# Layer 3's four-bit experts: two multiplications per batch on GpSimd, a new order of steps, rows normed during the context attention

## The diff under test

`L3Ffn.order` is written anew. Quantizing a unit is split into the steps scales (VectorE), range (the multiplication by the inverse scale, now on GpSimd, started at a signal from the rounding of the unit before), round (VectorE) and values (GpSimd, then the turn, the copy and, for hidden units, the down projection). The rows of the first seven batches are normed in the context attention (`CrossL3`), statistics on VectorE and the normed row on GpSimd; the last batch's row is normed in this stage. The diff, cut to its core:

```diff
+class CrossL3(Cross):
+
+
+    def __init__(self, k):
+        super().__init__(k, "l3x")
+        self.row_stats = Region(k.mem, k.small.at + 112, 16).take(16, parts=S)
+
+    def order(self):
+        for step in super().order():
+            yield step
+            kind, b, i = step
+            if kind == "turn4" and b and i == (3, 2):
+                yield "row", b - 1, 0
+
+    def dve_more(self, step, b, i, u):
+        s, V = self.s, self.nc.vector
+        if step == "row":
+            V.wait_ge(*s.y_read(b + 1))
+            if b:
+                V.wait_ge(*s.cn_ready(b))
+            norm_row_stats(self.k, b, self.row_stats, s.ctx_stat)
+        else:
+            super().dve_more(step, b, i, u)
+
+    def pool_more(self, step, b, i, u):
+        s = self.s
+        if step == "row":
+            norm_row(self.k, b, self.row_stats, s.ctx_stat(b + 1), s.ctx_rstd).then_inc(*s.cn_ready.up())
+        else:
+            super().pool_more(step, b, i, u)
+
+
...
-def four_bit_scales(k, src, gs, sc):
+def four_bit_rows(k):
+
+    return k.xnT.rearrange("p k b s -> p (k b s)").bitcast(BF16)[:, 0:2 * KD * HT].rearrange(
+        "p (i k n) -> p i k n", i=2, k=KD)
+
+
+def norm_row_stats(k, b, st, signal):
+
+    s, V = k.s, k.nc.vector
+    V.bn_stats(st[:, 0:6], k.x[:, b, :]).then_inc(*s.vstep.up())
+    V.wait_ge(*s.vstep.now())
+    V.memset(st[:, 10:11], 0.0)
+    V.bn_aggr(st[:, 6:8], st[:, 0:6]).then_inc(*s.vstep.up())
+    V.wait_ge(*s.vstep.now())
+    V.tensor_scalar(st[:, 8:9], st[:, 7:8], EPS, None, ALU.add).then_inc(*signal.up())
+
+
+def norm_row(k, b, st, after, signal):
+
+    G = k.nc.gpsimd
+    G.wait_ge(*after)
+    G.tensor_tensor(st[:, 9:10], st[:, 8:9], k.minus_half[0:S, :], ALU.pow).then_inc(*signal.up())
+    G.wait_ge(*signal.now())
+    return G.tensor_scalar(k.row_norms[:, b, :], k.x[:, b, :], st[:, 6:7], st[:, 9:10], ALU.subtract, ALU.mult)
+
+
+def four_bit_range(k, src, y, sc):
+
+    b3 = lambda a: a.rearrange("p (n k) -> p n k", k=16)
+    return k.nc.gpsimd.tensor_tensor(b3(y), b3(src), sc[:, 2].unsqueeze(2).broadcast_to([y.shape[0], sc.shape[2], 16]),
+                                     ALU.mult)
+
+
+def four_bit_rounded(k, y, t, signal):
+
+    c = Chain(k)
+    c.ts(y, y, 6.0, -6.0, ALU.min, ALU.max)
+    c.ts(t.bitcast(I32), y.bitcast(I32), 0x7F800000, None, ALU.bitwise_and)
+    c.ts(t, t, 1.0, 1.5 * 2.0 ** 22, ALU.max, ALU.mult, signal)
+    c.tt(y, y, t, ALU.add)
+
+
+def four_bit_values(k, values, y, sc):
+
+    b3 = lambda a: a.rearrange("p (n k) -> p n k", k=16)
+    return k.nc.gpsimd.tensor_tensor(b3(values), b3(y),
+                                     sc[:, 1].unsqueeze(2).broadcast_to([y.shape[0], sc.shape[2], 16]), ALU.mult)
+
+
+def four_bit_scales(k, src, gs, sc, signal=None):
 
...
     HID = 1024
+    UNITS = (("rows", 0), ("rows", 1)) + tuple(("hidden", b) for b in range(B))
 
...
     def order(self):
 
-        yield "norms", 0
-        yield "rows", 0
-        yield "norms", 1
+        N, U = len(self.UNITS), self.UNITS
+        yield "scales", 0
+        yield "range", 0
+        yield "norm", B - 1
+        yield "scales", 1
+        yield "round", 0
+        yield "range", 1
+        yield "values", 0
+        yield "round", 1
         yield "gate", 0
-        for b in range(B):
-            yield "hidden", b
-            if b + 1 < B:
-                yield "gate", b + 1
-            if b:
-                yield "sum", b - 1
-            yield "down", b
-            if b == 0:
-                yield "rows", 1
-        yield "sum", B - 1
-
-    def nth(self, step, i):
-
-        return [x for x in self.order() if x[0] in ("rows", "hidden")].index((step, i))
+        yield "scales", 2
+        yield "values", 1
+        yield "range", 2
+        for m in range(2, N + 2):
+            if 3 <= m <= N:
+                yield "values", m - 1
+            if m + 1 < N:
+                yield "gate", U[m + 1][1]
+            if m >= 4:
+                yield "sum", U[m - 2][1]
+            if m + 1 < N:
+                yield "scales", m + 1
+            if m < N:
+                yield "round", m
+            if m + 1 < N:
+                yield "range", m + 1
+
+    def rows_of(self, n):
+        kind, i = self.UNITS[n]
+        if kind == "rows":
+            half = self.k.row_norms[:, i * HALF:(i + 1) * HALF, :]
+            return half.rearrange("p b d -> p (b d)"), self.w["s_in"][0:S, 0:1]
+        return self.hids[:, i % 2, :], self.w["s_in"][0:S, 1:2]
 
...
     def dve(self):
-        k, s, V, st, w = self.k, self.s, self.nc.vector, self.k.stats4, self.w
+        k, s, V, st = self.k, self.s, self.nc.vector, self.k.stats
         V.tensor_copy(self.ident16, k.ident).then_inc(*s.wq_ready.up())
         for step, i in self.order():
-            if step == "norms":
-                if i:
-                    V.wait_ge(*s.vstep.now())
-                for j in range(HALF):
-                    V.bn_stats(st[:, j, 0:6], k.x[:, i * HALF + j, :]).then_inc(*s.vstep.up())
-                V.wait_ge(*s.vstep.now())
-                V.memset(st[:, 0, 10:11], 0.0).then_inc(*s.vstep.up())
-                for j in range(HALF):
-                    V.bn_aggr(st[:, j, 6:8], st[:, j, 0:6]).then_inc(*s.vstep.up())
-                V.wait_ge(*s.vstep.now())
-                V.tensor_scalar(st[:, :, 8], st[:, :, 7], EPS, None, ALU.add).then_inc(*s.stat_ready.up())
-            elif step == "rows":
-                V.wait_ge(*s.rstd_ready(i + 1))
-                for j in range(HALF):
-                    V.tensor_scalar(self.xn[:, j, :], k.x[:, i * HALF + j, :], st[:, j, 6:7], st[:, j, 9:10],
-                                    ALU.subtract, ALU.mult).then_inc(*s.vstep.up())
-                self.dve_four(self.nth(step, i), self.xn.rearrange("p b d -> p (b d)"), w["s_in"][0:S, 0:1])
+            if step == "norm":
+                norm_row_stats(k, i, st, s.stat_ready)
             elif step == "gate":
                 V.wait_ge(*s.silu_ready(i + 1))
                 V.scalar_tensor_tensor(
                     out=self.hids[:, i % 2, :].rearrange("p (h n) -> p h n", h=2), in0=k.banks[0:S, 2:4, :],
                     scalar=self.inv[0:S, 1:2], in1=self.sg.rearrange("p (h n) -> p h n", h=2), op0=ALU.mult,
                     op1=ALU.mult).then_inc(*s.hid_ready.up())
-            elif step == "hidden":
-                V.wait_ge(*s.hid_ready(i + 1))
-                self.dve_four(self.nth(step, i), self.hids[:, i % 2, :], w["s_in"][0:S, 1:2])
+            elif step == "scales":
+                kind, b = self.UNITS[i]
+                if kind == "hidden":
+                    V.wait_ge(*s.hid_ready(b + 1))
+                elif b:
+                    V.wait_ge(*s.xn_ready(1))
+                if i >= 3:
+                    V.wait_ge(*s.quant_ready(i - 2))
+                src, gs = self.rows_of(i)
+                four_bit_scales(k, src, gs, self.sc[i % 3], s.scales_ready)
+            elif step == "round":
+                V.wait_ge(*s.ranged(i + 1))
+                four_bit_rounded(k, self.y[i % 2], self.t, s.steps_ready)
+                V.wait_ge(*s.vstep.now())
+                V.tensor_tensor(self.y[i % 2], self.y[i % 2], self.t, ALU.subtract).then_inc(*s.sums_ready.up())
             elif step == "sum":
                 V.wait_ge(*s.down_full(i + 1))
                 V.scalar_tensor_tensor(out=k.x[:, i, :], in0=k.bank(6 + i % 2, S, D), scalar=self.inv[0:S, 2:3],
                                        in1=k.x[:, i, :], op0=ALU.mult, op1=ALU.add).then_inc(*s.y_read.up())
 
-    def dve_four(self, n, src, gs):
-        k, s, V = self.k, self.s, self.nc.vector
-        y, t, sc = self.y[n % 2], self.t[n % 2], self.sc[n % 2]
-        if n >= 2:
-            V.wait_ge(*s.quant_ready(n - 1))
-        four_bit_scales(k, src, gs, sc)
-        four_bit_sums(k, src, y, t, sc)
-        V.wait_ge(*s.vstep.now())
-        V.tensor_tensor(y, y, t, ALU.subtract).then_inc(*s.sums_ready.up())
-
     def pool(self):
-        k, s, G, st = self.k, self.s, self.nc.gpsimd, self.k.stats4
-        b3 = lambda a: a.rearrange("p (n k) -> p n k", k=16)
-        n = 0
+        k, s, G = self.k, self.s, self.nc.gpsimd
         for step, i in self.order():
-            if step == "norms":
-                norm_half_pool(k, i)
-            elif step in ("rows", "hidden"):
-                y, sc = self.y[n % 2], self.sc[n % 2]
-                G.wait_ge(*s.sums_ready(n + 1))
-                if n >= 2:
-                    G.wait_ge(*s.tp16_full(n - 1))
-                G.tensor_tensor(b3(self.values[n % 2]), b3(y), sc[:, 1].unsqueeze(2).broadcast_to([S, self.HID // 16, 16]),
-                                ALU.mult).then_inc(*s.quant_ready.up())
-                n += 1
+            if step == "norm":
+                norm_row(k, i, k.stats, s.stat_ready(1), s.rstd_ready).then_inc(*s.xn_ready.up())
+            elif step == "range":
+                G.wait_ge(*s.scales_ready(i + 1))
```

(71 more changed lines are left out.)

## The program it belongs to

```python
x = x + _L3_xattn_ref(_layernorm(x, axis=-1), ctx_512, ...)
x = x + _L3_ffn_ref(_layernorm(x, axis=-1), gate_w, up_w, down_w, s_in, s_in_down)

def fake_quant_nvfp4(x, global_scale):
    xb = x.reshape(sh[:-1] + (sh[-1] // BLOCK, BLOCK))          # BLOCK = 16
    amax = jnp.max(jnp.abs(xb), axis=-1, keepdims=True)
    sc = jnp.clip(amax / FP4_MAX * global_scale, 0.0, FP8_MAX)
    sc8 = sc.astype(jnp.float8_e4m3fn).astype(jnp.float32)
    dq = sc8 / global_scale
    safe_dq = jnp.where(dq == 0.0, 1.0, dq)
    a = jnp.clip(jnp.abs(xb) / safe_dq, 0.0, FP4_MAX)
    q = jnp.sign(xb) * _FP4_VALS[jnp.digitize(a, _FP4_MIDS)]
    return (q * dq).reshape(sh)

gate_out = nvfp4_linear(x, gate_w, s_in[0])                     # 256 -> 1024
up_out = nvfp4_linear(x, up_w, s_in[0])
hidden = jax.nn.silu(gate_out) * up_out
return nvfp4_linear(hidden, down_w, s_in_down[0])               # 1024 -> 256
```

## Where the time went without the edit

| what | before |
|---|---|
| time, median of 3 runs (lowest to highest) | 2450.63 us (2449.22 to 2451.55) |
| the profiled execution's own time | 2450.79 us |
| its span in the profile | 2449.5 us |
| TensorE busy | 2032.2 us (83%) |
| VectorE busy | 1405.0 us (57%) |
| GpSimd busy | 404.5 us (17%) |
| 2372 to 2438 us, in the last stage: VectorE busy of 66.00 us | 62.90 us |
| the same stretch: TensorE, GpSimd busy | 32.23 us, 10.05 us |
| the same stretch: mean granted TensorE clock | 0.63 |

### One profiled run, no edit

How to read it: one execution, slowest core, us unless ns; L and a number is a source line. 1 busy time by engine, 2 the same in 40 slices (tenths; PEclk the granted TensorE clock), 3 DMA queues, 4 the chain that set the end, 5 groups by cost and what they waited for, 6 DMA issues and landing times.

```text
span 2449.5 us, 56299 instructions
## 1 busy us (share of the span) xinstructions
PE 2032.2 (83%) x22720; PEld 1480.4 (60%) x22720; DVE 1405.0 (57%) x3825; ACT 849.7 (35%) x2970; POOL 404.5 (17%) x670
## 2 busy tenths in 40 slices
PE   7888888887997799899996878899899998789634
PEld 3777777775656566556785655566554545556422
DVE  5677777654525578653653632777353211678787
ACT  2233333333315566320332531666211111256411
POOL 3111111121201100010333521332000000300011
PEclk9655555699998899899997998999999999789856
DMA  3000000100400000300002000000030000000000
GB/s 129 3 4 4 4 4 4 73 1 7 166 0 2 7 11 11 130 1 22 1 1 123 1 1 7 8 11 4 1 143 0 1 0 1 1 17 11 1 0 16
DMA packets 7744, 57.13 MB, mean 23 GB/s; under 512 B 760, under 2 KB 5216, under 8 KB 5728
## 3 DMA queue, kind: packets, MB, share of 16 engines
q1 hardware_dynamic: 7488, 53.54, 5.7%
HBM read 52.62 MB, written 0.92 MB: 22 GB/s over the span
## 4 chain that ended last, share of the span: by engine, by line
PE 68%; DVE 13%; issue 11%; POOL 4%; ACT 4%; DMA 1%; POOLq 0%; DVEq 0%; ACTq 0%; SPq 0%
PE banks L259 40%; PE banks L1319 13%; PE banks L264 7%; PE banks L908 2%; PE banks L934 2%; ACT memory L1494 2%; DVE memory L1218 1%; PE banks L1466 1%; DVE memory L795 1%; ACT memory L956 1%; DVE memory L994 1%; DVE memory L1421 1%; DVE memory L1510 1%; DVE memory L1002 1%; DVE memory L785 1%
## 5 line engine op out<-in xcount | busy, mean ns | idle before, releaser
L259 PE MATMUL banks<-memory 128*112 128x256 f32 (+7 forms) x4192 | 1137.3, 428 | 81.8 <-ACT memory L1628 15.3
L259 PEld LDWEIGHTS banks<-memory 128*128 128x128 f32 (+3 forms) x4192 | 710.5, 197 | 413.3 <-issue 254.5
L264 PE MATMUL banks<-memory 112*125 112x112 f32 (+3 forms) x2000 | 310.1, 288 | 153.4 <-DVE memory L795 92.3
L264 PEld LDWEIGHTS banks<-memory 112*125 112x125 f32 (+3 forms) x2000 | 240.3, 173 | 270.4 <-issue 138.5
L1319 PE MATMUL banks<-memory 128*128 128x8 bf16 (+2 forms) x10752 | 305.9, 174 | 75.5 <-DVE memory L1421 74.1
L1319 PEld LDWEIGHTS banks<-memory 128*128 128x128 bf16 x10752 | 295.0, 104 | 87.1 <-DVE memory L1421 85.0
L956 ACT ACTIVATE memory<-banks,memory 112x375 f32<-112x375 f32 x384 | 215.4, 579 | 25.9 <-DVE memory L994 25.7
L994 DVE TENSOR_REDUCE memory<-banks 112x2 f32<-112x750 f32 x192 | 171.0, 933 | 49.6 <-PE banks L908 47.7
L1002 DVE COPY memory<-banks 125x448 f32<-125x448 f32 x192 | 116.5, 618 | 13.3 <-PE banks L264 9.0
L1343 ACT ACTIVATE memory<-memory 128x64 f32<-128x64 f32 x224 | 57.4, 256 | 171.4 <-DVE memory L1404 171.4
L1368 POOL TENSOR_SCALAR memory<-memory 128x16 f32<-128x16 f32 x224 | 60.1, 268 | 343.1 <-DVE memory L1421 343.1
(11 more groups left out here) (233 smaller groups left out, 2282.9 us busy)
## 6 DMA issues: line engine op xcount, KB each, us to landing
memory<-in_l2x SPq DMA_DIRECT2D x1, 7680.0 KB, 21.6
memory<-in_l2f SPq DMA_DIRECT2D x1, 7168.0 KB, 19.7
memory<-in_l1f SPq DMA_DIRECT2D x1, 4617.0 KB, 14.0
memory<-in_ctxT SPq DMA_DIRECT2D x24, 187.5 KB
memory<-in_l0a SPq DMA_DIRECT2D x1, 4224.0 KB, 16.2
memory<-in_l2f SPq DMA_DIRECT2D x1, 4096.0 KB, 12.5
memory<-in_l3f SPq DMA_DIRECT2D x1, 3073.0 KB, 21.7
memory<-in_l2a SPq DMA_DIRECT2D x1, 3072.0 KB, 18.2
```

The lines of the kernel that those rows point to most:

```text
L259: ins = self.nc.tensor.matmul(out, weights[i], acts[i], start=i == 0, stop=i == n - 1)
L264: return self.nc.tensor.transpose(out, in_, self.ident[0:n, 0:n])
```

## On the chip

New time over old: 1.0277, so slower.

The kernel became slower: 2516.95 us, the median of four runs (2512.11 to 2525.18), against 2449.93 us of the kernel before (four runs). The ratio is 1.0277, with a 95% interval of 1.0247 to 1.0307. The profiled execution took 2525.18 us (span 2523.8 us), the slowest of the four, so its stretches add up to some 8 us more than the median.

What follows compares the result with a forecast made beforehand. VectorE was taken to set the last stage's pace, with its hidden waits opened by the new order. Six longer periods (+53 us), start and end (-13) and context attention statistics (+1) gave +41 us: 2491 us, range 2478 to 2502.

Steps and rivals of the forecast that it cites:

- The direction: Whole kernel: it was forecast to become slower, 2491 us, with a chance of 0.92 for slower.
- the rows in the context attention: Context attention: the added statistics were put at perhaps 1 us in all.
- the period of the last stage: Last stage, between gate products: about 20.1 us instead of 11.28, with 10.05 us of VectorE work and 10.1 of idling.
- The order on TensorE: Last stage: values step, turn and down projection precede the next gate, so VectorE idles some 10.1 us that was hidden.
- the cycle: Last stage, gate products of batches 2 to 7: six longer periods, 6 x 8.8 = +53 us.
- The start and the end of the stage: Last stage: 13 us saved, with norms off VectorE's path and second-half rows rounded during the wait for first gates.
- The clock: TensorE: its clock may rise within the longer bursts and give some time back; no size given.

## Review

### Why the prediction was wrong

The direction and the main cause were right, the size was not: 2491 us was forecast, with a range up to 2502, and 2516.95 us measured, 26 us more. Three terms of the sum were too small, by the experiments and the profiles: the rows in the context attention (1 us forecast, 13.7 measured), the period of the last stage (53 us in six periods, 61 measured) and the end of that stage (nothing forecast, 6.8 us measured). No one of them alone explains the miss. The profile is of the slowest of the four runs, so the last two may be somewhat large.

**The order on TensorE: right.** The prediction said that the new list puts a unit's turn and down projection ahead of the projections that VectorE needs next, so that a serial chain of about 10.1 us opens between a rounding and the gate product. The trace shows that chain, with 9.4 to 10.5 us of idle VectorE ahead of each gate product from batch 2 on. This is the main cause of the measured outcome: with the gate put back ahead of the values step (GpSimd's multiplication with the turn, the copy and the down projection behind it) the kernel took 2458.49 us against 2447.15 of the kernel before, so the order alone accounts for some 56 of the 67.0 us lost.

**The rows in the context attention: the term that failed most.** The prediction put the statistics and normed rows at "perhaps 1 us", without a reason from a row. Added alone to the kernel before, they cost 13.7 us (2460.87 against 2447.15 us). In their place they delayed VectorE's next norm, and TensorE's wait for it rose from 1.24 to 1.74 us in each batch; in the changed kernel a batch at the full granted clock took 19.55 instead of 19.05 us. At the end they delayed a copy on GpSimd, for which TensorE waited 2.28 us. Some 8 of the 13.7 us went with the granted clock, 0.98 in this stretch before and 0.91 with the rows alone. With the same rows put right after the sum that makes them, where VectorE idled, the kernel took 2448.48 against 2449.11 us: no loss that can be seen. Spare time on an engine was not the question; what stood behind the inserted work was.

**The period: 20.1 us forecast, 21.5 measured** (128.73 us over six periods, from the gate product of batch 1 to that of batch 7). The wait in it was sized well, 9.95 us on average for 10.1; VectorE's work was not, 11.5 us for 10.05. The prediction took the range multiplication (by the inverse scale) as gone from VectorE, with 1.23 us saved. But GpSimd did it beside VectorE's addition and subtraction, and the subtraction grew from 1.22 to 2.83 us: the saving was taken back, and VectorE's work in a period is 0.2 us above the 11.28 us that the whole period took before. With that multiplication moved to where VectorE waits, the subtraction took 1.22 us again, though the kernel still took 2511.34 us. Over six periods the forecast of the cycle was +53 us and the trace gives 6 x (21.46 - 11.28) = +61 us.

The Trainium skill has the rule for this on the page "SBUF — State Buffer", in "Who interferes with whom": "A DVE instruction with two SBUF inputs contends with a GpSimd instruction that reads SBUF", and the one that comes second waits for the whole of the first. The trace agrees: 2.90 us for GpSimd's 1.93 and 2.84 us for VectorE's 1.22, when both overlap. The prediction did not apply it. The same section says that VectorE with one input in SBUF does not contend outside its two-port modes (in which it also uses the ports that it shares with GpSimd); the gate product, with its other input in the banks, took 1.27 us and GpSimd beside it 1.93 us, which agrees too.

**The start and the end of the stage: 13 us of saving forecast, 6.6 us measured** (61.05 us of the cycle less 54.48 us of the stage, in the profile). The forecast saved time because the norms leave VectorE's path and the second half's rows are rounded while VectorE waits for the first gates. That much came: the kernel before spent 12.07 us on the second half's rows between the gate products of batches 1 and 7 (79.75 us less six periods of 11.28), which are gone, and the start, up to the gate product of batch 1, took 33.45 instead of 34.71 us, though VectorE now waited there 3.22 us for the last batch's row. What the prediction left out is the end. From the last gate product to the last sum the kernel before took 17.83 us, with one rounding in it; the changed kernel takes 24.59 us, 6.8 more, as the new list leaves the rounding of the unit before to this place as well. VectorE's subtraction, the last step of each rounding, in the kernel before and twice in the changed one:

```profile
2436.84 1.22 DVE L3317 TENSOR_TENSOR memory<-memory 112x1024 f32<-112x1024 f32 x1
...
2503.01 2.83 DVE L3402 TENSOR_TENSOR memory<-memory 112x1024 f32<-112x1024 f32 x1
...
2511.15 1.23 DVE L3402 TENSOR_TENSOR memory<-memory 112x1024 f32<-112x1024 f32 x1
```

**The clock.** The prediction saw a chance that longer bursts on TensorE raise it. In the last stage it was granted 0.59 before and 0.56 after; nothing came back.

### What to carry to other kernels

When one list of steps orders all engines, read it once for each engine: moving a step on GpSimd's behalf also moved TensorE's work behind it, and one swap of two steps was worth some 56 us. Work for an idle engine belongs at a point where that engine waits for something else; the same small operations cost 13.7 us ahead of a norm that TensorE needed and nothing that can be seen right after a sum. GpSimd's multiplication should not stand beside operations of VectorE that read two arrays from memory, as here; beside the gate product, which reads the banks, both ran at their own speed (1.27 and 1.93 us). An order in which each unit is rounded one gate product later also leaves a rounding more behind the last gate product: 6.8 us here.

### What the runs showed of the hardware

- An operation of VectorE on two arrays in memory and one of GpSimd that overlap took about as long as one after the other: beside GpSimd's multiplication (2.90 us, alone 1.93) VectorE's subtraction took 2.84 us, and 1.22 with the multiplication moved away. Reading one array is not enough to be free of this: at the end of the changed kernel, beside GpSimd's 1.93 us, VectorE's clip took 2.24 us instead of 0.69. In the kernel before, a reduction over blocks beside GpSimd's 1.93 us (from 2360.13 us on) took its usual 1.21 us, and the small scaling behind it 0.90 instead of 0.25 us. Two rows of the changed kernel, then two of the kernel before:

```profile
2505.92 1.93 POOL L3190 TENSOR_TENSOR memory<-memory 112x1024 bf16<-112x1024 f32 x1 [1.16 <-DVE memory L3402]
2506.16 2.24 DVE L2735 TENSOR_SCALAR memory<-memory 112x1024 f32<-112x1024 f32 x1
...
2359.97 1.21 DVE L3115 TENSOR_REDUCE memory<-memory 112x64 f32<-112x1024 f32 x1
2361.21 0.90 DVE L2700 TENSOR_SCALAR memory<-memory 112x64 f32<-112x64 f32 x1
```

- The clock went with the wait: where TensorE waited 1.74 us for the norm, it fell to 1.2 GHz for parts of most batches (with the normed rows added alone to the context attention, five of seven stretches between sums were granted 0.92 or 0.85, and the short last one 0.78). With 1.24 us it stayed at 1.00 in all seven stretches with the rows put right after the sums, and fell to 0.92 in one full batch of the kernel before. The wait does not settle it alone, as one batch of the changed kernel kept 1.00 with 1.74 us. That the longer wait made the clock fall is likely but was not tried by itself.
